# Minus maximum turned on VectorE, rounded input turned in float32, and a thirteenth tile of each head added on GpSimd

**Trace summary.** One profiled execution on the slowest core, in us unless ns is written; L12 is line 12 of the kernel. 1 busy time (PEld: TensorE's weight loads), 2 busy tenths in 40 slices (PEclk: granted clock), 3 DMA queues, 4 the chain that ended last, 5 costly groups with the idle time before them and its releaser, 6 DMA issues. The chain is left out here.

```text
span 710.7 us, 15569 instructions; the slowest of 8 cores (706.5 to 710.7 us)
## 1 busy us (share of the span) xinstructions
PE 641.8 (90%) x4687; PEld 397.3 (56%) x4696; DVE 516.1 (73%) x734; ACT 377.2 (53%) x707; POOL 524.3 (74%) x279
## 2 busy tenths in 40 slices
PE   0589999899799999999999999999999999999874
PEld 0257776678555655655555556556555555555641
DVE  3998789857767687687686776876876868547675
ACT  2663334211036665666666666666666667765333
POOL 1984778855779779788797797797987977921245
PEclk9999999999959999999999999999999999999875
DMA  8900224462660212303303213023032000000011
GB/s 240 307 20 0 100 104 151 167 216 89 184 160 6 67 29 49 75 2 76 75 4 75 47 31 75 8 70 75 3 76 68 10 8 11 1 9 10 0 46 74
DMA packets 23696, 50.11 MB, mean 71 GB/s; under 512 B 4064, under 2 KB 6880, under 8 KB 22176
## 3 DMA queue, kind: packets, MB, share of 16 engines
q1 hardware_dynamic: 23616, 49.11, 24.6%
HBM read 31.79 MB, written 14.68 MB: 65 GB/s over the span
## 5 line engine op out<-in xcount | busy, mean ns | idle before, releaser
L183 DVE TENSOR_REDUCE maxima<-banks 128x1 f32<-128x1024 f32 x240 | 282.7, 1210 | 108.0 <-PE banks L172 107.7
L864 ACT ACTIVATE p_exponentials<-banks 128x512 f32<-128x512 f32 x512 | 277.5, 595 | 148.2 <-PE banks L929 147.7
L898 POOL TENSOR_TENSOR p_exp_sums<-p_exp_sums,p_exponentials 128x1024 f32<-128x1024 f32 x120 | 281.7, 2385 | 1.6 <-ACT p_exponentials L864 0.9
L937 PE MATMUL banks<-p_exponentials,v 128*32 128x256 f32 x2048 | 137.7, 387 | 0.0
L898 POOL TENSOR_TENSOR p_exp_sums<-p_exponentials 128x1024 f32<-128x1024 f32 x30 | 70.8, 2384 | 56.9 <-ACT p_exponentials L864 56.9
L937 PEld LDWEIGHTS banks<-p_exponentials,v 128*32 128x32 f32 x2048 | 53.7, 109 | 68.2 <-issue 46.3
L929 PE MATMUL banks<-rows_of_head 98*128 98x512 f32 x256 | 89.0, 429 | 0.0
L929 PE MATMUL banks<-p_q_rows,p_k_rows 98*128 98x512 f32 x256 | 87.3, 422 | 1.8 <-ACT p_exponentials L864 1.8
L172 PE MATMUL banks<-p_k_rows,p_q_rows 96*128 96x512 f32 x256 | 72.1, 399 | 4.6 <-DVE p_minus_max_lo L776 4.6
L172 PE MATMUL banks<-rows_of_head 96*128 96x512 f32 x224 | 68.3, 424 | 5.4 <-DVE p_minus_max_lo L776 4.2
L929 PEld LDWEIGHTS banks<-p_q_rows,p_k_rows 98*128 98x128 f32 x256 | 43.2, 188 | 32.6 <-issue 27.4
(11 more groups left out here) (130 smaller groups left out, 815.8 us busy)
## 6 DMA issues: line engine op xcount, KB each, us to landing
p_k_rows<-scratch_k SPq DMA_DIRECT2D x24, 256.0 KB, 4.6
rows_of_head<-scratch_k SPq DMA_DIRECT2D x21, 256.0 KB, 4.4
scratch_k<-p_rotated_hi SPq DMA_DIRECT2D x8, 512.0 KB, 3.5
scratch_k<-p_rotated_then_lo SPq DMA_DIRECT2D x8, 512.0 KB, 3.4
p_cos_sin_cos<-in_rope SPq DMA_DIRECT2D x4, 768.0 KB, 9.2
rows_of_head<-scratch_q SPq DMA_DIRECT2D x24, 128.0 KB, 4.7
p_q_rows<-scratch_q SPq DMA_DIRECT2D x24, 128.0 KB, 4.8
x<-in_x SPq DMA_DIRECT2D x8, 256.0 KB, 12.1
```

Source lines behind the costliest of these rows:

```text
L183: dve.tensor_reduce(mx[:, h % 2, r // 2, r % 2:r % 2 + 1], scores, AX.XY, ALU.max).then_inc(used, 1)
L864: act.activation(ex[:, kt % RING, c * 512:(c + 1) * 512], p_b[:, half % E_BANKS, :], ACT.Exp, scale=SCALE).then_inc(exp_done, 1)
L898: pool.tensor_tensor(dst, first, ex[:, k % RING, :], ALU.add).then_inc(added, 1)
L937: mm = pe.matmul(p_o[c * HD:(c + 1) * HD, :], v_all[:, kt, h * HD:(h + 1) * HD], ex[:, kt % RING, c * QC:(c + 1) * QC], start=(kt == 0), s ...
```

**Starting point.**

- time, median of 3 runs: 711.33 us (710.59 to 711.8)
- the profiled execution: its time, span of its slowest core: 712.2 us, 710.7 us
- spans of the 8 cores: 706.5 to 710.7 us
- busy: TensorE, VectorE, ScalarE, GpSimd: 641.8, 516.1, 377.2, 524.3 us
- TensorE idle before L172, ended by VectorE's low part of minus maximum (L776): 8.7 us in 15 waits
- transposes of the rounded input, bf16 (L106, phase one): 64, 7.5 us busy
- transposes of the second norm's output, float32 (L600): 64, 10.8 us busy
- ScalarE's second pass of the rounding (L100, phase one): 16 of 631 ns
- VectorE's write of the second norm's output (L455, phase one): 8 of 1370 ns and 8 of 851 ns
- mean GpSimd add of a tile of exponentials (L898): 2.385 us

**Computes.**

```python
x = L0_attn_x                                  # (4, 2048, 512) float32
x = x + 0.5 * ffn(layernorm(x))                # ffn: int8 weight 512x512
x = x + attention(layernorm(x))                # 16 heads of 32, rotary q and k
x = x + 0.5 * ffn(layernorm(x))

def ffn(x):
    x_scale = max(amax(|x|, axis=-1), 1e-6) / 127
    x_q = clip(round(x / x_scale), -128, 127)  # per token
    return (x_q @ weight_q.T) * x_scale * weight_scale + bias

def attention(x):
    q, k, v = x @ Wq.T + bq, x @ Wk.T + bk, x @ Wv.T + bv
    q, k = rope(q), rope(k)
    return softmax(q @ k.T / sqrt(32)) @ v @ Wo.T + bo
```

**Patch.** Phase two: each part of minus maximum is made in the layout in which the maxima lie (a column for each 128 queries), the high and low parts stand side by side in a 128x32 tile, and one VectorE transpose turns its four 32x32 squares. Four transfers, one for each square, take them to the rows of q. The TensorE transpose is gone, and with it the wait that kept the scores out of the shared bank. GpSimd adds tile 12 as well, so eleven adds a head, and TensorE sums tiles 13 to 15. The reciprocal of the sums is still four pieces a head, but one in each of four pairs.

Phases one and three: ScalarE's second pass of the rounding is gone. TensorE transposes the rounded float32 values, with the rounding constant still in them, and ScalarE's copy out of the bank takes the constant off. In phase one ScalarE instead of VectorE writes the second norm's output, the second tile of x is loaded ahead of the constants, the table of the square root is loaded at the start, and the weights are split one piece a step from step 4 on, not two.

```diff
@@ phases one and three
-def quantise(act, g, xn, xq, sm, scale, rounded, t1, quantised):
+def quantise(act, g, xn, sm, scale, rounded):
     act.wait_ge(scale, N_SCALE * g + 5)
     act.activation(xn[:, g % 2, :], xn[:, g % 2, :], ACT.Identity, bias=ROUND,
                    scale=statistic(sm, g, 11)).then_inc(rounded, 1)
-    wait(act, t1, g - 1)
-    act.wait_ge(rounded, g + 1)
-    act.activation(xq[:, g % 2, :], xn[:, g % 2, :], ACT.Identity, bias=-ROUND).then_inc(quantised, 1)
...
-        mm = pe.transpose(bank[:, c * P:(c + 1) * P], xq[:, g % 2, c * P:(c + 1) * P], id_bf[:])
+        mm = pe.transpose(bank[:, c * P:(c + 1) * P], xn[:, g % 2, c * P:(c + 1) * P], id_f[:])
...
-    act.activation(xqT[:, g % 2], bank.rearrange("p (c q) -> p c q", c=KC),
-                   ACT.Copy).then_inc(xqT_done, 1)
+    act.activation(xqT[:, g % 2], bank.rearrange("p (c q) -> p c q", c=KC), ACT.Identity,
+                   bias=-ROUND).then_inc(xqT_done, 1)
@@ phase one
-        return PIECES[2 * (t - 2):2 * (t - 1)] if t >= 2 else []
+        return PIECES[2 * (t - 2):2 * (t - 1)] if t in (2, 3) else PIECES[t:t + 1] if t >= 4 else []
...
         load_x(0)
+        load_x(1)
...
-        load_x(1)
         for n in range(3):
...
-                wait(dve, t2, gy)
-                dve.wait_ge(y_done, 2 * gy + 1)
-                dve.tensor_scalar(y[:], x_of(gy), statistic(sm, gy, 22), statistic(sm, gy, 24),
-                                  ALU.subtract, ALU.mult).then_inc(y_done, 1)
+                dve.wait_ge(y_scaled, 2 * gy + 1)
+                dve.tensor_scalar(statistic(sm, gy, 25), statistic(sm, gy, 22), statistic(sm, gy, 24), -1.0,
+                                  ALU.mult, ALU.mult).then_inc(y_scaled, 1)
...
+        act.wait_ge(root_ready, 1)
+        act.activation(statistic(sm, STATS - 1, 30), statistic(sm, STATS - 1, 31), ACT.Sqrt).then_inc(root_ready, 1)
         for t in range(STEPS + 1):
...
+            g = tile(t, Y)
+            if g is not None:
+                wait(act, t2, g)
+                act.wait_ge(y_scaled, 2 * g + 2)
+                act.activation(y[:], x_of(g), ACT.Identity, bias=statistic(sm, g, 25),
+                               scale=statistic(sm, g, 24)).then_inc(y_done, 1)
@@ phase two
-    EVEN = [0, 2, 4, 6, 8, 10]
+    EVEN = [0, 2, 4, 6, 8, 10, 12]
     ODD = [1, 3, 5, 7, 9, 11]
-    PE_TILES = [12, 13, 14, 15]
+    PE_TILES = [13, 14, 15]
...
-    INVERT_PAIRS, PIECES = (3, 4), 4
+    INVERT_PAIRS = (3, 4, 5, 6)
+    PIECES = len(INVERT_PAIRS)
...
-            sp.wait_ge(m_split, 2 * (h + 1))
-            for n, m in enumerate((m_hi, m_lo)):
-                sp.dma_start(qa[h % U][ROWS + n:ROWS + n + 1, :].bitcast(F32), m[:].bitcast(F32)).then_inc(m_row, 16)
+            sp.wait_ge(m_split, N_SPLIT * (h + 1))
+            rows = qa[h % U][ROWS:ROWS + 2, :].bitcast(F32).rearrange("n (r q) -> n r q", r=NQ)
+            for b in range(P // SQUARE):
+                part = slice(b * SQUARE, (b + 1) * SQUARE)
+                sp.dma_start(rows[:, :, part], m_turned[b * SQUARE:b * SQUARE + 2 * NQ, :]).then_inc(m_row, 16)
...
         def split_minus_max(h):
+            hi, lo = m_parts[:, 0:NQ].bitcast(F32R), m_parts[:, NQ:2 * NQ].bitcast(F32R)
+            wait(dve, nm_done, h)
+            dve.tensor_copy(hi, nm[:, h % 2, :]).then_inc(m_split, 1)
+            dve.wait_ge(m_split, N_SPLIT * h + 1)
+            dve.tensor_tensor(lo, nm[:, h % 2, :], hi, ALU.subtract).then_inc(m_split, 1)
             wait(dve, m_row, 16 * N_ROWS * h)
-            dve.wait_ge(turned, h + 1)
-            dve.tensor_copy(m_hi[:], p_turned).then_inc(m_split, 1)
-            dve.wait_ge(m_split, 2 * h + 1)
-            dve.tensor_tensor(m_lo[:], p_turned, m_hi[:], ALU.subtract).then_inc(m_split, 1)
+            dve.wait_ge(m_split, N_SPLIT * h + 2)
+            dve.transpose(m_turned[:], m_parts[:]).then_inc(m_split, 1)
...
-                if j == TURN_PAIR + 1 and h + 1 < H:
-                    split_minus_max(h + 1)
...
                 if j == MAX_PAIR and h + 1 < H:
                     minus_max(h + 1)
+                    split_minus_max(h + 1)
...
-            if r == FREED_BY_SPLIT:
-                pe.wait_ge(m_split, 2 * h)
...
-                if j == TURN_PAIR and h + 1 < H:
-                    turn_minus_max(h + 1)
```

More of the change, by code:

```diff
@@ L68, in deviation, with normalise_and_scale @@
     act.activation(statistic(sm, g, 7), statistic(sm, g, 7), ACT.Sqrt, bias=LN_EPS).then_inc(std, 1)
-def normalise_and_scale(dve, g, src, xn, sm, scale, std, quantised, between):
+def normalise_and_scale(dve, g, src, xn, sm, scale, std, t1, between):
     s = lambda c: statistic(sm, g, c)
@@ L77, in normalise_and_scale @@
     between[0]()
-    wait(dve, quantised, g - 1)
+    wait(dve, t1, g - 1)
     dve.wait_ge(scale, N_SCALE * g + 1)
@@ L97, in quantise, with transpose_rounded @@
                    scale=statistic(sm, g, 11)).then_inc(rounded, 1)
-    wait(act, t1, g - 1)
-    act.wait_ge(rounded, g + 1)
-    act.activation(xq[:, g % 2, :], xn[:, g % 2, :], ACT.Identity, bias=-ROUND).then_inc(quantised, 1)
-def transpose_xq(pe, g, xq, bank, id_bf, quantised, t1):
-    pe.wait_ge(quantised, g + 1)
+def transpose_rounded(pe, g, xn, bank, id_f, rounded, t1):
+    pe.wait_ge(rounded, g + 1)
     for c in range(KC):
-        mm = pe.transpose(bank[:, c * P:(c + 1) * P], xq[:, g % 2, c * P:(c + 1) * P], id_bf[:])
+        mm = pe.transpose(bank[:, c * P:(c + 1) * P], xn[:, g % 2, c * P:(c + 1) * P], id_f[:])
     mm.then_inc(t1, 1)
@@ L134 @@
 ROWS = 3 * HD
+SQUARE = 32
 NQ = OWN // P
@@ L227, in feed_forward_and_projections @@
     T, S, M = memory(nc, ctx, "p1_")
-    wf, ws, hb, id_bf, id_f, x1_all, v_all = (keep[n] for n in ("wf", "ws", "hb", "id_bf", "id_f", "x1", "v"))
+    wf, ws, hb, id_f, x1_all, v_all = (keep[n] for n in ("wf", "ws", "hb", "id_f", "x1", "v"))
     wqk_hi, wqk_lo, first_rows, mx, nm = (keep[n] for n in ("wqk_hi", "wqk_lo", "first_rows", "mx", "nm"))
@@ L236, in feed_forward_and_projections @@
     xn = T("x_normed", [P, 2, E], F32)
-    xq = T("x_quantised", [P, 2, E], BF16)
     xqT = T("x_quantised_T", [P, 2, KC, P], BF16)
@@ L250, in feed_forward_and_projections @@
     w_int = v_all[:, 0, :].bitcast(I8).rearrange("p (c n) -> p c n", c=KC)
-    p_tq = M("ps_xqT", [P, 2, 2, E], BF16)
+    p_tq = M("ps_xqT", [P, 2, E], F32)
     p_f = M("ps_ffn_then_scores", [P, 2, E], F32)
@@ L264, in feed_forward_and_projections @@
     stat1, scale1, std1 = S("norm1_statistics"), S("norm1_scale_step"), S("std1_done")
-    rounded, quantised, resid = S("rounded"), S("quantised"), S("residual_ready")
+    rounded, resid, root_ready = S("rounded"), S("residual_ready"), S("root_of_one_ready")
     t1, xqT_done, ffn, ffn_scaled = S("xq_transposed"), S("xqT_copied"), S("ffn_done"), S("ffn_scaled")
-    x1_done, n2, std2, y_done, t2 = S("x1_done"), S("norm2_statistics"), S("std2_done"), S("y_step"), S("y_transposed")
+    x1_done, n2, std2, y_scaled, y_done, t2 = (S("x1_done"), S("norm2_statistics"), S("std2_done"), S("y_scale_step"),
+                                               S("y_done"), S("y_transposed"))
     hi_done, lo_done = S("yT_hi_done"), S("yT_lo_done")
@@ L297, in scores_bank @@
     def scores_bank(n):
-        return p_f[:] if n % 2 == 0 else p_tq[:].rearrange("p b s e -> p b (s e)").bitcast(F32)
+        return p_f[:] if n % 2 == 0 else p_tq[:]
     def rotations_of(tiles):
@@ L356, in _ @@
                 stored(rotations_of(range(N3)))
-                sp.wait_ge(y_done, 2 * N1)
+                sp.wait_ge(y_done, N1)
                 load_q_rows(sp, d, 0, first_rows[0][0], rows_loaded[0])
@@ L374, in _ @@
     def _(dve):
-        dve.wait_ge(small_loaded, 16 * 2)
-        dve.tensor_copy(id_bf[:], id_f[:]).then_inc(ready, 1)
-        dve.tensor_scalar(hb[:], hb[:], 0.5, None, ALU.mult).then_inc(ready, 1)
+        dve.memset(statistic(sm, STATS - 1, 31), 1.0).then_inc(root_ready, 1)
         def nothing():
@@ L399, in evacuate_v @@
                 dve.wait_ge(bias_loaded, 16 * 2)
-                dve.wait_ge(ready, 3)
+                dve.wait_ge(ready, 2)
             if g % KC == 0:
@@ L438, in _ @@
             if gs is not None:
-                normalise_and_scale(dve, gs, x_of(gs), xn, sm, scale1, std1, quantised,
+                normalise_and_scale(dve, gs, x_of(gs), xn, sm, scale1, std1, t1,
                                     (statistics1, products, aggregate1_statistics2, low_parts))
@@ L445, in _ @@
                 dve.wait_ge(std2, gy + 1)
-                dve.reciprocal(statistic(sm, gy, 24), statistic(sm, gy, 23)).then_inc(y_done, 1)
+                dve.reciprocal(statistic(sm, gy, 24), statistic(sm, gy, 23)).then_inc(y_scaled, 1)
             if g2 is not None:
@@ L461, in _ @@
                     evacuate_v(g)
-            if t == 2:
+            if t == 1:
+                dve.wait_ge(small_loaded, 16 * 2)
```

(60 more changed lines are left out.)

**Estimate beforehand.** Phase two was taken as bound by TensorE, with GpSimd coming out level at 26.9 to 27.0 us a head; 711.3 - 16.5 (phase two) - 5 (phase one) = 690 us, 683 to 697 in 8 cases of 10.

**Effect.** The edit cost 26.2% of the run time.

The kernel became slower by a quarter: 897.4 us (median of 4 runs, 896.9 to 898.16) against 711.0 us before, ratio 1.2622 with a 95% interval of 1.26 to 1.2644. The prediction was 690 us, 683 to 697. The profiled execution after took 897.47 us; its cores span 892.6 to 895.9 us. In some executions the cores of one die ran longer at a lower granted clock; every time given here leaves those out.

The account below looks back on a forecast made before the run.

Parts of the forecast that it names:

- VectorE's turn of minus maximum: Phase two: VectorE's turn and the four small transfers have several us before the next head needs them.
- The strongest rival: Phase two: GpSimd's adds stretch to 2.55 us each, head 28.8 us, 11 us lost, 722 us total; slower given 3%.
- eleven of them: Phase two, GpSimd: eleven adds make 25.8 us a head, 26.6 us with the normalisation, 27.0 us at the mean of 2.385 us.
- the 0.57 us wait a head: Phase two: TensorE's wait for the split of minus maximum ends with the shared bank; 15 heads give back 8.7 us.
- 16.5: Phase two: gain of about 16.5 us, after up to 1 us lost because TensorE and GpSimd come out level.
- the tile sum: Phase two, TensorE: sum over four tiles took 1.91 us; one tile less gives 0.48 us a head, 7.2 us in all.
- the 0.1 us given for the transpose that leaves TensorE: Phase two: the transpose out of the way is worth some 0.1 us a head, 1.5 us.
- Phase one: Gives 5 us: relief of VectorE and GpSimd 4 us, earlier x load 1 us; about 2 us of slower transposes later returned.
- its eleventh add: Phase two, GpSimd: the eleventh add ends some 4 us into the next head, before its ring slot is wanted.
- Phase three: About even: a ScalarE pass less, slower transposes.

**Why the prediction was wrong.**

**The step that failed: VectorE's new instructions were costed by their size, and their slack by when their result is needed.** The prediction said that VectorE's turn of minus maximum had several us to spare before the next head needs it, and gave its instructions no price beyond that. The measured outcome, 897.4 us and not 690 us, comes from the first of them, a cast of 128x8 from SBUF to SBUF that waits for GpSimd. In 15 heads it took 11.7 us on average, and each time it ended 0.03 to 0.04 us after GpSimd's run of adds; with GpSimd idle it took 0.17 us. The slack was there: in one head the turned rows were ready at 433.92 us and first used at 443.74 us. What had none were the maxima that stand behind the cast in VectorE's order; TensorE waited 10.96 us for them.

With the cast and the subtraction replaced by reductions of the maxima, and nothing else changed, the kernel took 699.2 us. With only such a cast added to the kernel before, writing to a tile that nobody reads, it took 893.3 us. The old cast read a bank of TensorE, and it took 0.27 us beside the same adds: what looked like the same work moved to another layout had moved its input from PSUM to SBUF.

The Trainium skill, in "SBUF — State Buffer", section "Who interferes with whom", says that VectorE's copies, casts and `tensor_scalar` in their 2-port modes contend with GpSimd for a port pair that the two engines share, that an instruction with two SBUF inputs contends with GpSimd's reads, and that a reduction does not contend. The traces agree on all three: the cast stood 11.7 us, the subtraction 11.63 us once it came first, a reduction took 0.16 us. The same section says that whoever issues first gets the pair for its whole instruction while the other fully blocks. By that, and by adds of 2.36 us, the cast would wait 2.4 us at most, as an estimate. It took 11.4 to 12.6 us, past the add in progress and four or five more; in the kernel before with the cast added it took 9.5 to 10.6 us, in 14 of 15 heads past three more adds and a normalisation. With a pause of 0.76 us put into GpSimd's work the same cast took 2.54 us and the kernel 763.6 us. For this cast among these adds the measurement decides.

The trace of before had a sign of it. Lines of VectorE's timeline in phase one and of GpSimd's:

```profile
21.57 0.53 DVE L80 TENSOR_SCALAR p_x_normed<-x,p_statistics 128x512 f32<-128x512 f32 x1
...
24.99 1.28 POOL L517 TENSOR_TENSOR x<-x,p_ffn_scaled 128x512 f32<-128x512 f32 x1
...
25.28 1.27 DVE L80 TENSOR_SCALAR p_x_normed<-x,p_statistics 128x512 f32<-128x512 f32 x1
...
26.21 1.46 POOL L521 TENSOR_TENSOR x<-x,half_ffn_bias_rows 128x512 f32<-128x512 f32 x1
```

The same VectorE instruction took 0.53 us with GpSimd idle and 1.27 us issued beside an add. A duration that varies by more than double for one form was here a wait that no semaphore shows.

These lines also show a limit of the account. GpSimd's next add followed at once, at 26.21 us, and yet VectorE got in: it ended at 26.55 us, 0.28 us after the first add, and the second add took 1.46 us in place of 1.27. In phases one and three of that execution this happened 16 times, and there the trace agrees with that section of the Trainium skill. So VectorE does not always have to wait until GpSimd is without work. Why the 8-number cast and subtraction are passed over at every add of phase two, and the 512-number instruction is let in between two adds of phase one, no run here tried: size, type and the kind of adds all differ.

**The strongest rival had the wrong victim.** The prediction feared that GpSimd's adds would stretch. They took 2.36 us each, against 2.385 us before, and eleven of them 25.7 us against the 25.8 us forecast. It was VectorE that stood.

**The cost per head was larger than the wait.** A head grew from 27.7 us (with the reductions) to 41.0 us (with the cast), 13.3 us more. TensorE's waits are 10.96 + 0.35 us in place of 0.63, 10.7 us more. The other 2.6 us are the same matmuls taking longer, 29.66 us busy a head in place of 27.07: after the stop the granted clock is 0.50 for about 6 us, and sixteen products with v take 1.94 us in place of 1.07.

**A second step was wrong and would have stood without the cast: the 0.57 us wait a head.** The prediction took TensorE's wait for VectorE's low part, 8.7 us in all, to be given back when the bank is free. With the bank free and no long cast a wait was there again, 0.63 us a head and 9.4 us in all, now for the maxima. First VectorE at this place in the kernel before, then with the reductions:

```profile
420.06 2.35 DVE L183 TENSOR_REDUCE maxima<-banks 128x1 f32<-128x1024 f32 x2
422.33 0.27 DVE L774 CAST p_minus_max_hi<-banks 8x128 fp32r<-8x128 f32 x1
422.71 0.28 DVE L776 TENSOR_TENSOR p_minus_max_lo<-banks,p_minus_max_hi 8x128 fp32r<-8x128 f32 x1
```

```profile
410.73 1.19 DVE L182 TENSOR_REDUCE maxima<-banks 128x1 f32<-128x1024 f32 x1
411.84 0.54 DVE L815 RECIPROCAL p_one_over_sum<-p_sum 128x64 f32<-128x64 f32 x1
412.30 2.29 DVE L182 TENSOR_REDUCE maxima<-banks 128x1 f32<-128x1024 f32 x2
```

The row of before was read rightly: the maxima were done at 422.41 us, TensorE stopped at 422.56 and went on at 423.13, after the low part at 422.99. But VectorE was only 0.15 us ahead there, and the change put new work between the maxima, the split with its turn (409.89 to 410.80 us with the reductions) and a piece of the reciprocal in each of four pairs. With the reductions TensorE stopped at 412.98 us and the maxima it needed were still in work. Moving one 0.54 us reciprocal away from that place took the wait to 4.7 us in all and the kernel from 699.2 to 695.6 us.

The 15 heads gave 15 x (28.07 - 27.71) = 5.4 us in the kernel with the reductions, not 16.5: the tile sum gave its 0.43 us a head, the wait grew by 0.06 us, and the 0.1 us given for the transpose that leaves TensorE does not show. Phase one and the stretch around the heads gave about 2 us more than forecast, so the kernel is 9 us over 690 us and not 11.

**Right.** The tile sum fell by 1.91 - 1.48 = 0.43 us a head against 0.48 forecast; with tile 12 back on TensorE the kernel took 705.3 us, so this part is worth 6 us. GpSimd kept 1.2 us of slack a head, and its eleventh add ended 3.0 us into the next head, against some 4 us forecast. Phase one was put at 5 us: the first maxima's products of phase two start at 195.27 us before, 188.00 us after and 189.39 us with reductions, 5.9 to 7.3 us earlier. Phase three is even: from the start of the last product of the output projection to the end of the span it is 710.7 - 683.25 = 27.4 us before and 696.9 - 669.48 = 27.4 us with reductions. None of this could show in the measured time, since the cast's wait outweighed it by far.

**What to carry to other kernels.**

Before an instruction goes to VectorE beside a busy GpSimd, ask where its inputs lie: a copy or cast from SBUF to SBUF, or two inputs in SBUF, can stand until GpSimd next pauses, as 8 numbers a partition did here, while a reduction, a 32x32 turn or a read of PSUM went through here at 0.2 to 0.3 us. Take as the bad case the rest of the run that GpSimd makes without a gap at that moment, not the rest of one of its instructions. Ask what stands behind the instruction in VectorE's order, not only when its result is needed. And where a wait is to be removed, look at how far ahead the releasing engine is at that place and what the change adds there: 0.15 us was not enough, and the wait came back under another name.

**What was not expected of the hardware.**

- A VectorE cast of 8 numbers a partition stood 9.5 to 12.6 us, through several back-to-back GpSimd instructions. GpSimd did not give way between two of these 128x1024 adds that followed at once, and did where it paused for 0.76 us; to a 128x512 `tensor_scalar` it gave way between two GpSimd instructions 16 times, and the second, of 128x512, took 1.44 us or more in place of 1.27.
- The stand is shown as busy time of VectorE (176.4 us in 16 casts), so the shares by engine hide it; the mean of the group, 11,023 ns for 128x8, gives it away.
- Stops of 1.78 and 0.83 us on TensorE were followed by a granted clock of 0.50, in one head for some 7 us from the second stop on. In the next head, with stops of 1.75 and 0.83 us, the pair of products after them still took 0.70 us and the clock fell only then, for about 3 us, and sixteen products with v again took 1.94 us. What sets the length was not tried.
